# Layer 2's token mixing: the mix with the predecessor moved into the weights, products with the shifted tile, groups written out

## The chip, the cores and the metric

The kernel runs on one core of a Trainium2 chip. The metric is the device time of one execution in microseconds (us), median of three runs. Engines are named as the profile names them: PE is TensorE (PEld its weight loads), DVE VectorE, ACT ScalarE, POOL GpSimd, SP SyncE, which here only issues DMAs and clears semaphores.

## What is computed

A transformer of four layers over x of 32 batches, 128 tokens, 128 features, f32. Each layer adds a gated attention and then a gated feed-forward part, each fed with the layer norm of x. Attention differs by layer (layer 2's is wide: 16 heads of 64). The feed-forward of layers 0, 1 and 3 is a mixture of experts; that of layer 2 is token mixing:

```python
x_prev = jnp.concatenate([jnp.zeros((B, 1, C), x.dtype), x[:, :-1, :]], axis=1)
xr = mu_r * x + (1.0 - mu_r) * x_prev
xk = mu_k * x + (1.0 - mu_k) * x_prev
r = jax.nn.sigmoid(jnp.einsum('btc,dc->btd', xr, W_r))
k = jnp.einsum('btc,dc->btd', xk, W_k)
k_act = jnp.square(jax.nn.relu(k))
out = r * jnp.einsum('btc,dc->btd', k_act, W_v)
# and around it:  x = x + jnp.tanh(g_ffn[2]) * out(layernorm(x))
```

`mu_r` and `mu_k` have one value per input feature.

## The kernel before

The whole of x (`X`, tokens on the partitions) and its normalized, turned copy (`xnT`, features on the partitions, 32 x 128 tokens = 4096 columns) stay in on-chip memory. The program is a list of phases written by hand for each engine, and after each phase all five engines meet (L193: drain, count up `phase_done`, wait for all). Inside a phase the order on an engine is the order of its code, and semaphores tie the engines to each other. For layer 2 the phases are: two layer norms, wide attention, layer norm, token mixing; then layer 3's layer norm.

`layer_norm` (L275): VectorE turns the statistics into mean and variance in eight small operations (L313 to L323). GpSimd then raises the variance to the power -0.5, four batches at a time (L354), and forms the shift (L356). With these VectorE (L332) and ScalarE (L380) normalize two batches each, TensorE turns them (L369), ScalarE stores to `xnT` (L394).

`token_mix` (L2078) works through NG4 = 8 groups of four batches, 512 columns of `xnT` each; buffers and banks are double, by the parity of g. For group g:

- ScalarE writes x times (1 - mu) into `faded`, for r and for k (L2137). `mu` and `rest` = 1 - mu are columns, one value per partition; VectorE forms `rest` at the start of the phase (L2150).
- VectorE writes `mixed` = mu times x plus `faded` shifted by a token: 127 of 128 tokens of each batch in one operation for r and one for k (L2169), the first token of each batch in a small one (L2168).
- TensorE multiplies `mixed` with `wr` (L2115) and `wk` (L2116), f32.
- ScalarE applies relu to k (L2143) and the sigmoid to r (L2145); VectorE squares (L2175).
- TensorE multiplies the square with `wv` (L2126); VectorE multiplies the result with the gate and r to `y32` (L2158), called y here.
- TensorE turns y back in four transposes (L2121); VectorE adds to `X` (L2179) and takes the next norm's statistics (L2182, four of them).

A step g of the code holds on each engine work of several groups: TensorE r and k of g, transposes of g-3, value product of g-1; VectorE y of g-2, mixing of g, square of g-1, X add of g-3. Steps 0 to 3 and 8 to 10 are written out, 4 to 7 run in a loop of two turns with two steps each (L2101). The meeting at the phase's start is also where SyncE issues the loads of the next attention's weights.

Of the kernel before, what the change touches and what calls it, by code (L numbers as in the profile page):

```python
# [13 lines left out]
ALU = mybir.AluOpType  # L14
# [4 lines left out]
D = 128  # L19
# [106 lines left out]
def body(nc, A, out, B, upto, ctx):  # L126
# [1201 lines left out]
    def ffn_weights(l):  # L1328

        W_ffn.restart()  # L1330
        if l == 2:
            w = {n: W_ffn.take([D], F32) for n in ("wr", "wk", "wv")}
            w["mu"] = W_ffn.take([4], F32)
            loads = [(w[n], A[f"F2_{n}"]) for n in ("wr", "wk", "wv")] + [(w["mu"][:, 0:2], A["F2_mu"])]
            return w, loads
# [741 lines left out]

    def token_mix():  # L2078
# [4 lines left out]
        faded = work.take([2, 2, 512], F32)  # L2083
        mixed = work.take([2, 2, 512], F32)
# [4 lines left out]
        mu, rest = w["mu"][:, 0:2], w["mu"][:, 2:4]  # L2089
        mu_ready, faded_done, mixed_done, rk_ready, r_done, relu_done, sq_done, v_ready, y_done, yb_ready, x_done = (  # L2090
            phase_sem("experts", k) for k in ("mu_ready", "faded_done", "mixed_done", "rk_ready", "r_done", "relu_done",
                                    "sq_done", "v_ready", "y_done", "yb_ready", "x_done"))

        def ok(g):
            return not isinstance(g, int) or 0 <= g < NG4

        def rounds(eng, step):
            for g in range(4):
                step(g, g % 2)
            if NG4 > 4:  # L2100
                with eng.Fori(2, NG4 // 2) as r:  # L2101
                    step(2 * r, 0)
                    step(2 * r + 1, 1)
            for g in range(NG4, NG4 + 3):
                step(g, g % 2)

        def tensor(pe):
            pe.wait_ge(ffn_loaded[2], 16 * len(loads))

            def step(g, p):  # L2110
                if ok(g):
                    pe.wait_ge(mixed_done, g + 1)
                    wait(pe, r_done, g - 1)
                    wait(pe, relu_done, g - 1)
                    pe.matmul(PS[p][:], w["wr"], mixed[:, p, 0, :], start=True, stop=True)  # L2115
                    pe.matmul(PS[2 + p][:], w["wk"], mixed[:, p, 1, :], start=True, stop=True).then_inc(rk_ready, 1)  # L2116
# [12 lines left out]
        def scalar(act):  # L2129
            act.wait_ge(mu_ready, 1)  # L2130

            def step(g, p):
                if ok(g):
                    x = xnT[:, bass.ds(g * 512, 512)]
                    wait(act, mixed_done, g - 1)
                    for i in range(2):
                        last = act.activation(faded[:, p, i, :], x, ACT.Copy, scale=rest[:, i:i + 1])  # L2137
                    last.then_inc(faded_done, 1)
                if ok(g - 1):
                    q = 1 - p  # L2140
                    act.wait_ge(rk_ready, g)
                    wait(act, sq_done, g - 2)
                    act.activation(relu[:, q, :], PS[2 + q][:], ACT.Relu).then_inc(relu_done, 1)  # L2143
                    wait(act, y_done, g - 2)
                    act.activation(r_gate[:, q, :], PS[q][:], ACT.Sigmoid).then_inc(r_done, 1)  # L2145
            rounds(act, step)

        def vector(dve):
            dve.wait_ge(ffn_loaded[2], 16 * len(loads))
            dve.tensor_scalar(rest, mu, -1.0, 1.0, ALU.mult, ALU.add).then_inc(mu_ready, 1)  # L2150
            dve.wait_ge(mu_ready, 1)

            def step(g, p):
                if ok(g - 2):
                    dve.wait_ge(v_ready, g - 1)
                    dve.wait_ge(r_done, g - 1)
                    wait(dve, yb_ready, g - 4)
# [217 lines left out]
```

## Time and profile before

| | |
|---|---|
| median of three runs | 1850.63 us (1849.74 to 1851.54) |
| the profiled execution | 1850.84 us, its span 1848.8 us |
| busy: PE, DVE, ACT, POOL | 80%, 64%, 63%, 52% of the span |
| token mixing | 1353.5 to 1417.7 us of the span |
| busy in it: PE, DVE, ACT, POOL | 37.3, 36.2, 19.8, 0 us |

The span is cut by the meetings, so a phase begins on all engines at once. An engine's busy time in a phase against the phase's length tells whether one engine is the bound or whether engines wait for each other in turns. The chain of waits that the page gives covers only the last 190 us of the span, in layer 3's experts, and has no link in token mixing. A product of f32 operands stands in the trace as two records (x2), and its duration contains a tail that overlaps the next; what a product costs in a row of them is read from start to start.

### The profile page before, as it was taken

How to read it: one execution, taken by the hardware profiler on the slowest of the kernel's cores; microseconds unless marked ns; L12 is line 12 of the kernel's file. 1: busy time of each engine (PE TensorE's matmuls, PEld its weight loads, DVE VectorE, ACT ScalarE, POOL GpSimd, SP SyncE). 2: the span in 40 equal slices, each digit the busy share in tenths (PEclk: the TensorE clock that was granted, in tenths of full speed). 3: DMA queues.
4: the chain of work that ended last, by engine and by line, in shares of the span. 5: the costliest groups of instructions: out<-in, count | busy, mean ns of one | idle time of the engine just before them, and what ended most of it. 6: DMA issues, size and time to landing. Idle time of an engine off the chain costs nothing. (4 is left out here: it accounts for less than half of the span.)

```text
span 1848.8 us, 50176 instructions
## 1 busy us (share of the span) xinstructions
PE 1476.3 (80%) x17632; PEld 1032.3 (56%) x17647; DVE 1188.5 (64%) x2804; ACT 1167.2 (63%) x2291; POOL 968.9 (52%) x934
## 2 busy tenths in 40 slices
PE   4698997599975999579649999999865599945886
PEld 2366664355543666335337888888722366634664
DVE  4466764677765877466667777777545587756332
ACT  3366677455554999567657777777553499962432
POOL 3366676144444889435544444444412488964553
PEclk7899997699986999579869999999967699955999
DMA  5322220000003332010000000000002333131110
GB/s 149 81 61 62 64 60 9 6 1 1 1 14 87 96 96 60 1 46 1 5 1 3 2 3 3 3 3 3 2 7 104 90 95 94 45 92 33 43 51 16
DMA packets 75666, 73.58 MB, mean 40 GB/s; under 512 B 10580, under 2 KB 69434, under 8 KB 75204
## 3 DMA queue, kind: packets, MB, share of 16 engines
q1 hardware_dynamic: 72340, 64.50, 12.1%
q0 software_dynamic: 3120, 6.30, 1.2%
q8 instruction: 132, 2.16, 0.5%
q14 instruction: 74, 0.61, 0.1%
HBM read 40.23 MB, written 25.62 MB: 36 GB/s over the span
## 5 line engine op out<-in xcount | busy, mean ns | idle before, releaser
L1213 POOL TENSOR_TENSOR work<-work 128x512 f16<-128x512 f32 x384 | 435.3, 1161 | 151.5 <-ACT work L1051 143.7
L1125 DVE TENSOR_REDUCE work<-bank 128x4 f16<-128x512 f32 x384 | 257.3, 690 | 67.2 <-PE bank L970 64.8
L1050 ACT ACTIVATE work<-bank 128x512 f16<-128x512 f32 x384 | 242.9, 633 | 86.6 <-PE bank L982 80.0
L1051 ACT ACTIVATE work<-bank 128x512 f32<-128x512 f32 x384 | 243.8, 635 | 0.0
L785 POOL TENSOR_TENSOR work<-work 128x512 f16<-128x512 f32 x128 | 147.8, 1160 | 177.4 <-ACT work L652 176.2
L1633 POOL TENSOR_TENSOR work<-work 128x512 f16<-128x512 f32 x112 | 129.8, 1161 | 188.8 <-ACT work L1627 187.7
L1571 PE MATMUL bank<-xnT,stacks 128*128 128x512 f16 x744 | 189.1, 384 | 6.8 <-DVE work L1645 4.0
L970 PE MATMUL bank<-stacks 128*128 128x512 f16 x384 | 149.6, 392 | 31.2 <-DMA stacks<-in_k_rows 21.2
L997 PE MATMUL bank<-stacks,work 128*128 128x9 f16 x1536 | 152.5, 168 | 8.7 <-POOL work L1213 6.7
L354 POOL TENSOR_TENSOR ln_small<-ln_small,minus_half 128x4 f32<-128x4 f32 x72 | 73.6, 1023 | 148.7 <-DVE ln_small L323 148.7
L982 PE MATMUL bank<-work,stacks 128*128 128x128 f16 x1536 | 150.7, 221 | 1.0 <-ACT work L1051 0.4
L999 PE MATMUL bank<-stacks,work 128*128 128x9 f16 x1536 | 151.4, 167 | 0.0
L998 PE MATMUL bank<-stacks,work 128*128 128x9 f16 x1536 | 151.4, 167 | 0.0
L982 PEld LDWEIGHTS bank<-work,stacks 128*128 128x128 f16 x1536 | 113.6, 98 | 66.2 <-ACT work L1051 12.8
L997 PEld LDWEIGHTS bank<-stacks,work 128*128 128x128 f16 x1536 | 131.7, 96 | 30.6 <-issue 24.9
L1620 ACT ACTIVATE work<-bank 128x512 f32<-128x512 f32 x160 | 95.5, 598 | 83.1 <-PE bank L1571 82.7
L1571 PEld LDWEIGHTS bank<-xnT,stacks 128*128 128x128 f16 x744 | 100.9, 138 | 72.2 <-DVE work L1645 10.0
L369 PE MATMUL bank<-ident_f,work 128*128 128x128 f32 x256 | 70.2, 431 | 85.8 <-ACT work L380 64.6
L998 PEld LDWEIGHTS bank<-stacks,work 128*128 128x128 f16 x1536 | 125.0, 96 | 19.3 <-issue 18.6
L1571 PE MATMUL bank<-work,stacks 128*128 128x512 f16 x480 | 127.9, 379 | 9.0 <-ACT work L1615 4.1
L1655 DVE TENSOR_TENSOR work<-work,bank 128x512 f32<-128x512 f32 x152 | 104.2, 686 | 33.1 <-ACT work L1620 22.8
L721 DVE SCALAR_TENSOR_TENSOR stacks<-bank,stacks 128x512 f16<-128x512 f32 x128 | 87.6, 685 | 58.4 <-ACT stacks L663 58.1
(283 smaller groups left out, 3907.5 us busy)
## 6 DMA issues: line engine op xcount, KB each, us to landing
heads<-work SPq DMA_DIRECT2D x144, 128.0 KB, 2.4
stacks<-heads SPq DMA_DIRECT2D x192, 96.0 KB
work<-ctxT SPq DMA_DIRECT2D x24, 256.0 KB, 3.5
X<-in_x SPq DMA_DIRECT2D x4, 512.0 KB, 6.7
stacks<-in_ctx SPq DMA_DIRECT2D x4, 512.0 KB, 6.3
W_ffn<-in_F_up SPq DMA_DIRECT2D x1, 2048.0 KB, 7.6
W_ffn<-in_F_down SPq DMA_DIRECT2D x1, 2048.0 KB, 11.7
rows<-X SPq DMA_DIRECT2D x1, 2048.0 KB, 8.8
```

The source lines that it names most:

```text
L785: pool.tensor_tensor(Plo[:, n % 4, :], P32[:, n % 4, :], Phi[:, n % 4, :], ALU.subtract).then_inc(s["plo_pool"], 1)
L970: pe.matmul(ps[:].rearrange("p (h k) -> p h k", h=4), Q[par][:, quad, tok], K[par][:, quad, :, tok], start=not masked, stop=True, skip_gro ...
L982: last = pe.matmul(ps[:, 128 * j:128 * j + 128], K[par][:, quad, j, tok], Q_max[:, bp, quad, :], start=not masked, stop=True, skip_group_c ...
L997: pe.matmul(dst, hi, V[par][:, kk, 0, h, :], start=True, stop=False, skip_group_check=True)
L998: pe.matmul(dst, hi, V[par][:, kk, 1, h, :], start=False, stop=False, skip_group_check=True)
L999: last = pe.matmul(dst, lo, V[par][:, kk, 0, h, :], start=False, stop=True, skip_group_check=True)
L1050: act.activation(Phi[:, quad, :], ps[:], ACT.Exp, scale=scale)
L1051: act.activation(P32[:, quad, :], ps[:], ACT.Exp, scale=scale).then_inc(s["exp_done"], 1)
L1125: dve.tensor_reduce(dst, PS[quad % 2][:].rearrange("p (h k) -> p h k", h=4), AX, ALU.max).then_inc(s["max_done"], 1)
L1213: pool.tensor_tensor(Plo[:, quad, :], P32[:, quad, :], Phi[:, quad, :], ALU.subtract).then_inc(s["plo_pool"], 1)
L1571: last = pe.matmul(dst, a(x), b(y), start=(start and i == 0), stop=(stop and i == 2))
L1633: eng.tensor_tensor(hid16[:, t % NH, 1, :], hid[:, t % 3, :], hid16[:, t % NH, 0, :], ALU.subtract).then_inc(lo_dve if lo_on_dve[t] else l ...
```

## The change

`mixed_weights` is new. It makes four weight tiles of 128 x 128, in a new tile `mixed` beside the weights: `wr` times mu, `wr` times 1 - mu, and the same for `wk`. It runs on GpSimd, merged ahead of the layer norm's own GpSimd code in the phase before token mixing. In `token_mix` nothing is mixed any more: `mixed_product` multiplies the first of a pair with x and adds, in the same bank, the product of the second with x shifted by one token, written to tokens 1 to 127 of each of the four batches. `faded`, `mixed` (the tile of tokens), and their semaphores go. The eight groups and three closing steps are all written out. The steps are also arranged anew: relu and sigmoid of g stand on ScalarE in step g (before in g+1), VectorE has square of g, y of g-1, X add of g-3, in this order; on TensorE k comes ahead of r.

```diff
@@ -1331,6 +1331,7 @@
         if l == 2:
             w = {n: W_ffn.take([D], F32) for n in ("wr", "wk", "wv")}
             w["mu"] = W_ffn.take([4], F32)
+            w["mixed"] = W_ffn.take([2, 2, D], F32)
             loads = [(w[n], A[f"F2_{n}"]) for n in ("wr", "wk", "wv")] + [(w["mu"][:, 0:2], A["F2_mu"])]
             return w, loads
         n, E = TILES[l], EXPERTS[l]
@@ -2075,45 +2076,59 @@
 
         return dict(tensor=tensor, scalar=scalar, vector=vector, gpsimd=gpsimd)
 
+    mix_step = sem("mix_step")
+
+    def mixed_weights():
+
+
+        w, loads = ffn_weights(2)
+        mu, rest = w["mu"][:, 0:2], w["mu"][:, 2:4]
+
+        def gpsimd(pool):
+            pool.wait_ge(ffn_loaded[2], 16 * len(loads))
+            pool.tensor_scalar(rest, mu, -1.0, 1.0, ALU.mult, ALU.add).then_inc(mix_step, 1)
+            pool.wait_ge(mix_step, 1)
+            for i, name in enumerate(("wr", "wk")):
+                pool.tensor_scalar(w["mixed"][:, i, 0, :], w[name], mu[:, i:i + 1], None, ALU.mult)
+                last = pool.tensor_scalar(w["mixed"][:, i, 1, :], w[name], rest[:, i:i + 1], None, ALU.mult)
+            last.then_inc(mix_step, 1)
+        return dict(gpsimd=gpsimd)
+
     def token_mix():
 
 
         w, loads = ffn_weights(2)
         work.restart()
-        faded = work.take([2, 2, 512], F32)
-        mixed = work.take([2, 2, 512], F32)
         r_gate = work.take([2, 512], F32)
         relu = work.take([2, 512], F32)
         squared = work.take([2, 512], F32)
         y32 = work.take([2, 512], F32)
-        mu, rest = w["mu"][:, 0:2], w["mu"][:, 2:4]
-        mu_ready, faded_done, mixed_done, rk_ready, r_done, relu_done, sq_done, v_ready, y_done, yb_ready, x_done = (
-            phase_sem("experts", k) for k in ("mu_ready", "faded_done", "mixed_done", "rk_ready", "r_done", "relu_done",
-                                    "sq_done", "v_ready", "y_done", "yb_ready", "x_done"))
+        rk_ready, r_done, relu_done, sq_done, v_ready, y_done, yb_ready, x_done = (
+            phase_sem("experts", k) for k in ("rk_ready", "r_done", "relu_done", "sq_done", "v_ready", "y_done", "yb_ready", "x_done"))
 
         def ok(g):
-            return not isinstance(g, int) or 0 <= g < NG4
+            return 0 <= g < NG4
 
         def rounds(eng, step):
-            for g in range(4):
+            for g in range(NG4 + 3):
                 step(g, g % 2)
-            if NG4 > 4:
-                with eng.Fori(2, NG4 // 2) as r:
-                    step(2 * r, 0)
-                    step(2 * r + 1, 1)
-            for g in range(NG4, NG4 + 3):
-                step(g, g % 2)
 
         def tensor(pe):
-            pe.wait_ge(ffn_loaded[2], 16 * len(loads))
+            pe.wait_ge(mix_step, 2)
+
+            def mixed_product(i, ps, g):
+                x = xnT[:, 512 * g:512 * g + 512]
+                pe.matmul(ps[:], w["mixed"][:, i, 0, :], x, start=True, stop=False, skip_group_check=True)
+                by_batch = ps[:].rearrange("p (b t) -> p b t", b=4)
+                return pe.matmul(by_batch[:, :, 1:128], w["mixed"][:, i, 1, :], x.rearrange("p (b t) -> p b t", b=4)[:, :, 0:127],
+                                 start=False, stop=True, skip_group_check=True)
 
             def step(g, p):
                 if ok(g):
-                    pe.wait_ge(mixed_done, g + 1)
+                    wait(pe, relu_done, g - 1)
                     wait(pe, r_done, g - 1)
-                    wait(pe, relu_done, g - 1)
-                    pe.matmul(PS[p][:], w["wr"], mixed[:, p, 0, :], start=True, stop=True)
-                    pe.matmul(PS[2 + p][:], w["wk"], mixed[:, p, 1, :], start=True, stop=True).then_inc(rk_ready, 1)
+                    mixed_product(1, PS[2 + p], g)
+                    mixed_product(0, PS[p], g).then_inc(rk_ready, 1)
                 if ok(g - 3):
                     pe.wait_ge(y_done, g - 2)
                     wait(pe, x_done, g - 4)
@@ -2127,59 +2142,34 @@
             rounds(pe, step)
 
         def scalar(act):
-            act.wait_ge(mu_ready, 1)
-
             def step(g, p):
                 if ok(g):
-                    x = xnT[:, bass.ds(g * 512, 512)]
-                    wait(act, mixed_done, g - 1)
-                    for i in range(2):
-                        last = act.activation(faded[:, p, i, :], x, ACT.Copy, scale=rest[:, i:i + 1])
-                    last.then_inc(faded_done, 1)
+                    act.wait_ge(rk_ready, g + 1)
+                    wait(act, sq_done, g - 1)
+                    act.activation(relu[:, p, :], PS[2 + p][:], ACT.Relu).then_inc(relu_done, 1)
+                    wait(act, y_done, g - 1)
+                    act.activation(r_gate[:, p, :], PS[p][:], ACT.Sigmoid).then_inc(r_done, 1)
+            rounds(act, step)
+
+        def vector(dve):
+            def step(g, p):
+                if ok(g):
+                    dve.wait_ge(relu_done, g + 1)
+                    wait(dve, v_ready, g - 1)
+                    dve.tensor_tensor(squared[:, p, :], relu[:, p, :], relu[:, p, :], ALU.mult).then_inc(sq_done, 1)
                 if ok(g - 1):
                     q = 1 - p
-                    act.wait_ge(rk_ready, g)
-                    wait(act, sq_done, g - 2)
-                    act.activation(relu[:, q, :], PS[2 + q][:], ACT.Relu).then_inc(relu_done, 1)
-                    wait(act, y_done, g - 2)
-                    act.activation(r_gate[:, q, :], PS[q][:], ACT.Sigmoid).then_inc(r_done, 1)
-            rounds(act, step)
-
-        def vector(dve):
-            dve.wait_ge(ffn_loaded[2], 16 * len(loads))
-            dve.tensor_scalar(rest, mu, -1.0, 1.0, ALU.mult, ALU.add).then_inc(mu_ready, 1)
-            dve.wait_ge(mu_ready, 1)
-
-            def step(g, p):
-                if ok(g - 2):
-                    dve.wait_ge(v_ready, g - 1)
-                    dve.wait_ge(r_done, g - 1)
-                    wait(dve, yb_ready, g - 4)
-                    dve.scalar_tensor_tensor(y32[:, p, :], PS[4 + p][:], gates[:, 6:7], r_gate[:, p, :], ALU.mult, ALU.mult).then_inc(y_done, 1)
-                if ok(g):
-                    x = xnT[:, bass.ds(g * 512, 512)]
-                    xs = x.rearrange("p (b t) -> p b t", b=4)
-                    dve.wait_ge(faded_done, g + 1)
-                    wait(dve, rk_ready, g - 1)
-                    for i in range(2):
-                        m = mixed[:, p, i, :].rearrange("p (b t) -> p b t", b=4)
-                        f = faded[:, p, i, :].rearrange("p (b t) -> p b t", b=4)
-
-                        dve.tensor_scalar(m[:, :, 0:1], xs[:, :, 0:1], mu[:, i:i + 1], None, ALU.mult)
-                        last = dve.scalar_tensor_tensor(m[:, :, 1:128], xs[:, :, 1:128], mu[:, i:i + 1], f[:, :, 0:127], ALU.mult, ALU.add)
-                    last.then_inc(mixed_done, 1)
-                if ok(g - 1):
-                    q = 1 - p
-                    dve.wait_ge(relu_done, g)
-                    wait(dve, v_ready, g - 2)
-                    dve.tensor_tensor(squared[:, q, :], relu[:, q, :], relu[:, q, :], ALU.mult).then_inc(sq_done, 1)
+                    dve.wait_ge(v_ready, g)
+                    dve.wait_ge(r_done, g)
+                    wait(dve, yb_ready, g - 2)
+                    dve.scalar_tensor_tensor(y32[:, q, :], PS[4 + q][:], gates[:, 6:7], r_gate[:, q, :], ALU.mult, ALU.mult).then_inc(y_done, 1)
                 if ok(g - 3):
                     dve.wait_ge(yb_ready, g - 2)
-                    xs = X[:, bass.ds((g - 3) * 4, 4), :]
+                    xs = X[:, (g - 3) * 4:(g - 3) * 4 + 4, :]
                     dve.tensor_tensor(xs, xs, PS[7 - p][:].rearrange("p (b d) -> p b d", b=4), ALU.add).then_inc(x_done, 1)
                     dve.wait_ge(x_done, g - 2)
                     for k in range(4):
-                        dve.bn_stats(stats[:, bass.ds((g - 3) * 4 + k, 1), :], X[:, bass.ds((g - 3) * 4 + k, 1), :])
+                        dve.bn_stats(stats[:, (g - 3) * 4 + k, :], X[:, (g - 3) * 4 + k, :])
             rounds(dve, step)
 
         return dict(tensor=tensor, scalar=scalar, vector=vector)
@@ -2258,6 +2248,8 @@
             if l != 2:
                 first, others = split_weights(l)
                 norm = merge(merge(first, norm), others)
+            if l == 2:
+                norm = merge(mixed_weights(), norm)
             if l == 3:
                 norm = merge(norm, biases_in_parts())
             phases.append(norm)
```

On TensorE, at the place of group 3 of token mixing. Before (L2115 and L2116 are r and k of group 3 with the mixed tile, L2121 the transposes of group 0, L2126 the value product of group 2, then the loop starts):

```order
L2126 MATMUL bank5<-work,W_ffn 128x512 [waits experts_sq_done]
L2115 MATMUL bank1<-work,W_ffn 128x512 [waits experts_relu_done,experts_r_done,experts_mixed_done]
L2116 MATMUL bank3<-work,W_ffn 128x512
L2121 MATMUL bank6<-ident_f,work 128x128 [waits experts_y_done]
L2121 MATMUL bank6<-ident_f,work 128x128 x3
L2126 MATMUL bank4<-work,W_ffn 128x512 [waits experts_y_done,experts_sq_done]
L2101 UNCONDITIONAL_BRANCH
L2101 ISA
```

Now (L2121 and L2123 are the product with x and the one with shifted x, first for k, then for r; L2136 are the transposes, L2141 the value product):

```order
L2141 MATMUL bank5<-work,W_ffn 128x512 [waits experts_sq_done]
L2121 MATMUL bank3<-xnT,W_ffn 128x512 [waits experts_r_done,experts_relu_done]
L2123 MATMUL bank3<-xnT,W_ffn 128x4x127
L2121 MATMUL bank1<-xnT,W_ffn 128x512
L2123 MATMUL bank1<-xnT,W_ffn 128x4x127
L2136 MATMUL bank6<-ident_f,work 128x128 [waits experts_y_done]
L2136 MATMUL bank6<-ident_f,work 128x128 x3
L2141 MATMUL bank4<-work,W_ffn 128x512 [waits experts_y_done,experts_sq_done]
```

Two products have become four in a row, and the wait for the mixed tile is gone from them; what they wait for is that ScalarE has read the banks two groups back.

On VectorE, one step with all its parts. Before, step 3 (L2158 is y of group 1, L2168 and L2169 the mixing of group 3, L2175 the square of group 2, L2179 and L2182 X add and statistics of group 0):

```order
L2158 SCALAR_TENSOR_TENSOR work<-bank5,gates,work 128x512 [waits experts_r_done,experts_v_ready]
L2168 TENSOR_SCALAR work<-xnT,W_ffn 128x4 [waits experts_rk_ready,experts_faded_done]
L2169 SCALAR_TENSOR_TENSOR work<-xnT,W_ffn,work 128x4x127
L2168 TENSOR_SCALAR work<-xnT,W_ffn 128x4
L2169 SCALAR_TENSOR_TENSOR work<-xnT,W_ffn,work 128x4x127
L2175 TENSOR_TENSOR work<-work 128x512 [waits experts_v_ready,experts_relu_done]
L2179 TENSOR_TENSOR X<-X,bank6 128x512 [waits experts_yb_ready]
L2182 BN_STATS stats<-X 128x6 [waits experts_x_done]
L2182 BN_STATS stats<-X 128x6 x3
```

Now, step 6 (L2159 is the square of group 6, L2165 y of group 5, L2169 and L2172 X add and statistics of group 3):

```order
L2159 TENSOR_TENSOR work<-work 128x512 [waits experts_v_ready,experts_relu_done]
L2165 SCALAR_TENSOR_TENSOR work<-bank5,gates,work 128x512 [waits experts_yb_ready,experts_r_done,experts_v_ready]
L2169 TENSOR_TENSOR X<-X,bank7 128x512 [waits experts_yb_ready]
L2172 BN_STATS stats<-X 128x6 [waits experts_x_done]
L2172 BN_STATS stats<-X 128x6 x3
```

The mixing has gone from between y and the square; y now stands behind the square of the following group.

On GpSimd, the head of the layer norm ahead of token mixing, as it is now (L785 belongs to wide attention, L2089 forms 1 - mu, L2092 and L2093 the four weight tiles, L354 and L356 are the norm's first power and shift):

```order
L785 TENSOR_TENSOR work<-work 128x512 [waits att_pv_done,att_exp_done] x21
L2089 ISA
L2089 TENSOR_SCALAR W_ffn<-W_ffn 128x2 [waits ffn_loaded2,phase_done]
L2092 TENSOR_SCALAR W_ffn<-W_ffn 128x128 [waits mix_step]
L2093 TENSOR_SCALAR W_ffn<-W_ffn 128x128
L2092 TENSOR_SCALAR W_ffn<-W_ffn 128x128
L2093 TENSOR_SCALAR W_ffn<-W_ffn 128x128
L354 TENSOR_TENSOR ln_small<-ln_small,minus_half 128x4 [waits ln_dve]
L356 TENSOR_TENSOR ln_small<-ln_small 128x4 [waits ln_pow]
```

Before, L354 followed L785 directly; it now stands behind five operations, whose operands were loaded two phases earlier.

## Rows read from the trace of the kernel before

**Rows 1.** Windows, token mixing: us, engines busy (instructions), TensorE's granted clock, DMA share, GB/s.
```profile
1353.50:1417.70 64.20, 37.30 (x80) 15.76 (x80) 36.19 (x89) 19.83 (x33) 0.00 (x0) 0.78 0.02 4
```

**Rows 2.** Waits in token mixing: engine line waited for, total us, times, longest.
```profile
ACT work L2143 <- PE bank L2116: 36.2, 7, 6.7
PE bank L2115 <- DVE work L2169: 22.6, 7, 4.2
```

**Rows 3.** Timeline: start, us, engine, line, operation, count, [idle <-releaser]; last full turn.
```profile
1404.43 0.73 DVE L2158 SCALAR_TENSOR_TENSOR work<-bank,gates,work 128x512 f32<-128x512 f32 x1
...
1406.80 1.12 PE L2115 MATMUL bank<-work,W_ffn 128*128 128x512 f32 x2 [3.43 <-DVE work L2169]
...
1407.76 1.02 PE L2116 MATMUL bank<-work,W_ffn 128*128 128x512 f32 x2
...
1408.62 0.60 PE L2121 MATMUL bank<-ident_f,work 128*128 128x128 f32 x4
...
1409.05 1.02 PE L2126 MATMUL bank<-work,W_ffn 128*128 128x512 f32 x2
...
1409.39 0.69 DVE L2179 TENSOR_TENSOR X<-X,bank 128x512 f32 x1 [2.05 <-PE bank L2121]
...
1411.21 0.75 DVE L2158 SCALAR_TENSOR_TENSOR work<-bank,gates,work 128x512 f32<-128x512 f32 x1
```

**Rows 4.** Timeline, first products of token mixing; windows in wide attention.
```profile
1357.08 2.05 PE L2115 MATMUL bank<-work,W_ffn 128*128 128x512 f32 x2 [4.22 <-DVE work L2169]
...
1360.62 1.04 PE L2115 MATMUL bank<-work,W_ffn 128*128 128x512 f32 x2
...
1361.50 1.02 PE L2116 MATMUL bank<-work,W_ffn 128*128 128x512 f32 x2
...
956.00:958.00 2.00, 2.00 (x23) 2.00 (x21) 1.38 (x2) 0.63 (x2) 2.00 (x3) 0.53 0.04 8
...
984.00:1300.00 316.00, 314.44 (x5742) 267.68 (x5743) 244.41 (x557) 239.67 (x500) 145.79 (x139) 1.00 0.01 3
```

**Rows 5.** Timeline on VectorE, tail of token mixing.
```profile
1411.88 0.68 DVE L2175 TENSOR_TENSOR work<-work 128x512 f32<-128x512 f32 x1
...
1413.98 0.73 DVE L2158 SCALAR_TENSOR_TENSOR work<-bank,gates,work 128x512 f32<-128x512 f32 x1
1414.63 0.68 DVE L2179 TENSOR_TENSOR X<-X,bank 128x512 f32<-128x512 f32 x1
...
1416.13 0.67 DVE L2179 TENSOR_TENSOR X<-X,bank 128x512 f32<-128x512 f32 x1
1416.84 0.87 DVE L2182 BATCH_NORM_STATS2 stats<-X 128x6 f32<-128x128 f32 x4
```

**Rows 6.** Timeline, wide attention on TensorE: accumulating f32 products, and pieces of 65 columns.
```profile
1335.28 2.05 PE L616 MATMUL bank<-W_att,W_ffn 128*128 128x128 f32 x16 [0.67 <-ACT W_ffn L676]
...
1322.10 0.19 PE L599 MATMUL bank<-stacks,work 128*128 128x65 f16 x1
1322.13 0.19 PE L600 MATMUL bank<-stacks,work 128*128 128x65 f16 x1
```

**Rows 7.** Timeline, start of the norm and start of token mixing.
```profile
1338.11 0.22 DVE L313 TENSOR_TENSOR ln_small<-stats 128x32 f32<-128x32 f32 x1
...
1339.46 1.02 POOL L354 TENSOR_TENSOR ln_small<-ln_small,minus_half 128x4 f32<-128x4 f32 x1 [9.80 <-DVE ln_small L323]
...
1353.55 0.17 DVE L2150 TENSOR_SCALAR W_ffn<-W_ffn 128x2 f32<-128x2 f32 x1 [2.72 <-ACTq L195]
```

**Rows 8.** Groups (xcount | busy us, mean ns) and timeline, GpSimd and VectorE, layer 3's norm.
```profile
L1741 POOL TENSOR_SCALAR b_part<-b_part,gateT 128x128 bf16<-128x128 bf16 x3 | 1.8, 605 | 0.1
L1723 POOL TENSOR_SCALAR b_rows<-b_rows 128x128 f32<-128x128 f32 x1 | 0.5, 518 | 0.0
...
1647.70 2.44 DVE L332 TENSOR_SCALAR work<-X,ln_small 128x128 f32<-128x128 f32 x2
1647.77 2.23 POOL L1721 MEMSET W_att<- 128x2560 f32 x1
```

## Prediction

> **What bounds the kernel now.** The page first: 1848.8 us of span, TensorE busy 80%, no engine near full. The change touches one phase out of many, and phases are closed by a meeting of all engines, so what it is worth is read from that phase and from the layer norm ahead of it. [rows 1] are the stretch of token mixing, 1353.5 to 1417.7. No engine is full: TensorE 37.3 of 64.2 us, VectorE 36.2, ScalarE 19.8, GpSimd idle, and the granted clock is 0.78 on average. [rows 2] say who waits for whom: ScalarE 36.2 us for the key product (L2116), TensorE 22.6 us for the mixed tile (L2169); and in [rows 3] VectorE waits for the turned result (L2121). That is a ring, not a bound engine. [rows 3] are one turn of it: VectorE writes the output product, then mixes two tiles (four operations), only then can TensorE start (1406.80), and VectorE waits for TensorE's turned result, queued behind those two products (1409.39). From y at 1404.43 to the next y at 1411.21 are 6.8 us at the full clock. Such a ring has idle stretches of TensorE, and with them the mean clock of 0.78: where it has fallen, a product takes about 1.8 us instead of 0.9 [rows 4] and the turn is longer.
>
> **What goes.** Per group: two ScalarE copies with a scale (L2137), four VectorE operations (L2168, L2169), and with them the whole wait of TensorE on VectorE. VectorE keeps square 0.68, y 0.73, X add 0.68 and statistics 0.87, together 3.0 us a group [rows 5]; ScalarE keeps two operations (relu and sigmoid).
>
> **What comes on TensorE.** Two products become four per group: key with x and with shifted x, gate the same. The order also changes: relu, square and the value product of a group all have a full turn of TensorE's other work to hide in. Value product g-1 follows r and k of g, and the transposes are two groups behind. Its waits therefore fall due late: square g-1 is ready about 1.4 us after k and r of g-1 end, while TensorE has 3.4 us of the next four products in front of it. So I take TensorE as running without a gap, and it is the bound: 4.7 us a group (5 x 0.86 + 0.43 below) against VectorE's 3.0.
>
> Price of one f32 product of 512 columns at the full clock: from start to start, L2116 at 1407.76 to L2121 at 1408.62 is 0.86 us; four transposes 0.43 us (1408.62 to 1409.05) [rows 3]. The rows' durations (1.02) hold a tail of 0.16 that overlaps the next. The shifted product has 508 columns, written as four pieces one column off; no row of before shows one in f32. From below its bound is the same 0.86 (0.85 by columns). From above: L616 adds eight f32 products of 128 columns into one bank, 16 records in 2.05 us, with no pause for accumulating, and L599 to L601 write pieces of 65 columns, every other one at an odd column, 0.03 us apart, which is 65 columns at full rate [rows 6]. I take 0.86 because those are the nearest rows; a factor of two or three stays as a rival.
>
> Until the last group's four products have ended, TensorE runs 32 products, 6 value products and 4 sets of transposes: 38 x 0.86 + 4 x 0.43 = 34.4 us.
>
> **The clock.** Token mixing starts at 1.2 GHz: in before the first product is at 1357.08, the third at 1360.62, 1.77 us each, the fourth 0.88 us later: about 3.6 us at the low level. At the other dense start after a norm, wide attention's, the window 956 to 958 still has 0.53, some 4 us into it [rows 4]. Of such a stretch half is lost: 1.9 us. After that TensorE never idles, so nothing lets the clock fall; in wide attention, 314.4 of 316 us busy, it is 1.00 throughout [rows 4]. Bounds: 0 (clock already up) and 3.5 us (a stretch of 7).
>
> **Head and tail.** Head 0.1 us: the first products need only the weights, made a phase earlier (before: 3.5 us from 1353.55 to 1357.08, gone). After the last product, counted from its end (0.16 later than its slot): relu at +0.04, square at +0.65, y of group 6 at +1.35 (its value product ends at +1.3), and then VectorE works through the operations of before's tail [rows 5]: y 0.65 from start to start (1413.98 to 1414.63), X add with its statistics 1.50 (1414.63 to 1416.13), the last pair 1.58 to its end. So X 4 at +2.0, y 7 at +3.5, X 5 at +4.15, X 6 at +5.65, X 7 at +7.15, the end at 8.8 us. Transposes and the value product of 7 lie beside it.
>
> New phase: 0.1 + 34.4 + 1.9 + 0.2 + 8.8 = 45.4 us. Old: 1353.55 to 1417.71 [rows 5, 7], 64.2 us. **Gain 18.8 us.**
>
> **The weights' mixing on GpSimd.** Five operations stand at the head of the layer norm's GpSimd queue, ahead of the power for group 0 (L354), on which the first normalization waits [rows 7]; GpSimd has nothing to do before (9.80 us idle before L354), so it can start with the phase, at about 1338.1 as VectorE does. A 128x128 f32 tensor_scalar on it took 0.52 us, in bf16 with a column operand 0.61 [rows 8]. So, with 0.3 us estimated for the two-column operation and its semaphore, 0.3 + 4 x 0.53 = 2.4 us, to 1340.5, where L354 began at 1339.46: 1.0 us late. And two of L332 on VectorE took 2.44 us beside a GpSimd memset of 2.23 that started inside them, and both ended together [rows 8]: one engine held the other up. Here VectorE's eight small operations (1.3 us from 1338.11) lie beside GpSimd's five. Bounds of the delay: 0 (the four at half the row's 0.52, which hides them beside VectorE's chain) and 2.4 (both in full one behind the other). I take 1.6 us, in the middle; the norm's groups follow each other at the pace of ScalarE and GpSimd, so the delay stays to the end.
> The Trainium skill ("SBUF — State Buffer", Who interferes with whom) calls this an exclusive lock of VectorE and GpSimd, held for a whole instruction. The trace agrees, with the 2.44 us. By the rule alone I would take the end at 2.4 us, 0.8 more.
>
> Three semaphores fewer to clear (SP, hidden), and the loop's branches gone: nothing. The next attention's weights are issued as the phase starts and wanted when the next norm starts, now at about 1400.
>
> **Sum:** -18.8 + 1.6 = -17.2 us. The profiled execution took 1850.84 us, 0.2 above the median of 1850.63; forecast against the median 1833.4 us.
>
> **Rivals.**
> *A, the shifted product is slow, and the kernel slower than before.* The four pieces start one f32 column into the bank and read x at pieces of 127. If writing or reading them holds the array up by a factor f, 16 products cost 16 x 0.86 x (f - 1). It decides from f = 2.25, 1.1 us more each; at f = 3 it is +27.5, 1861 us. For it: no such f32 row. Against: [rows 6]. 3%. With f between 1.2 and 2 the time is 1836 to 1847: 6%.
> The Trainium skill ("SBUF — State Buffer", in the part on Door 1) says that PSUM lines hold two f32 and that any non-contiguous PSUM pattern significantly slows matmuls. That is rival A. L599's odd pieces speak against it here, though each of them is contiguous, and no run here shows four pieces in one instruction.
> *B, the clock.* If the stream stayed at 1.2 GHz, TensorE would need 68.8 us, the phase 78, the kernel 1866 us. Against: the f32 products at 1360.62 came 0.88 us apart after 3.6 us of such products [rows 4]. 3%.
> *C, the stream has gaps* (the change doesn't do all it says): each product pays what the first of a run pays (1406.80 to 1407.76, 0.96 us), because a weight load isn't hidden. +38 x 0.1 = 3.8: 1837 us. For: the first of each run shows it. Against: the second doesn't [rows 3]. 10%.
> *D, VectorE becomes the bound:* 3.0 us a group against 4.7; it would need half as much again. Under 1%, in C.
>
> **How the numbers follow.** Forecast 78%, C 10, A mild 6, A hard 3, B 3. Around the forecast: clock -1.9 to +1.6, norm -1.5 to +0.8, runs and later phases' clock about 1 either way. They won't all fall together: 1829 to 1837; with C and the mildest of A up to 1840, which leaves the rest of A, B and a little of each end outside. A measurement here tells 0.2% (3.7 us) from nothing. Faster by more: 78 + 10 + 6, less 1 for the end of A: 0.93. Slower: 0.06. Same: 0.01.
>
> **What would show it.** Token mixing some 45 us long; TensorE's windows full from its first microsecond and the clock 1.00 from about 4 us on; 4.7 us from one group's first product to the next; ScalarE and VectorE waiting for TensorE, TensorE for nobody; shifted products 0.86 us from start to start; L354's first start some 3.0 us after the phase's, not 1.4; the norm 1 to 2 us longer. Wrong would be: a shifted product above 1 us (A), windows at 0.50 past the second group (B), TensorE's idle time named before value products or transposes (C, D), or GpSimd's operations above 0.8 us each.

## The result and the profile after

| | before | after |
|---|---|---|
| median | 1851.09 us (4 runs) | 1833.76 us (1832.90 to 1835.97, 4 runs) |
| ratio | | 0.9906, 95% interval 0.9891 to 0.9921 |
| profiled execution (span) | 1850.84 (1848.8) us | 1834.16 (1832.2) us |
| norm, from first L313 to first work of token mixing | 15.4 us | 16.8 us |
| token mixing | 64.2 us | 46.1 us |
| both, from L313 to the next norm's L313 | 79.7 us | 63.0 us |

The windows of after in token mixing, 4 us each (columns as in [rows 1]), and the whole phase. They answer to [rows 1].

```profile
1354.00:1358.00 4.00, 3.29 (x7) 1.85 (x8) 0.00 (x0) 1.13 (x2) 0.00 (x0) 0.50 0.16 46
1358.00:1362.00 4.00, 4.00 (x6) 1.54 (x5) 0.00 (x0) 0.00 (x0) 0.00 (x0) 0.56 0.10 20
1362.00:1366.00 4.00, 4.00 (x11) 1.72 (x10) 0.69 (x1) 2.71 (x4) 0.00 (x0) 1.00 0.00 0
...
1390.00:1394.00 4.00, 4.00 (x14) 2.05 (x13) 2.17 (x7) 0.81 (x2) 0.00 (x0) 1.00 0.00 0
1394.00:1398.00 4.00, 2.38 (x12) 1.05 (x10) 3.95 (x9) 0.28 (x1) 0.00 (x0) 1.00 0.00 0
...
1355.70:1401.90 46.20, 41.22 (x112) 19.42 (x112) 22.87 (x56) 10.08 (x17) 0.00 (x0) 0.91 0.02 6
```

From 1362 to 1394 TensorE is busy 4.00 of 4 us in every window and the granted clock is 1.00; VectorE never has more than 2.9 of 4 us there. The first windows stand at 0.50 and 0.56. At the end TensorE is done and VectorE full: the tail.

Who waits for whom in the same phase, against [rows 2]:

```profile
ACT work L2149 <- PE bank L2123: 28.5, 8, 6.7
DVE work L2159 <- ACT work L2149: 25.7, 8, 10.1
...
PE bank L2136 <- DVE X L2169: 1.8, 2, 1.5
```

L2149 is relu, L2159 the square: ScalarE and VectorE wait for TensorE. The 22.6 us in which TensorE waited for the mixed tile are gone; all that it waits for is 1.8 us in the tail.

The timeline of one step, group 4 to group 5, where the kernel before had [rows 3]:

```profile
1375.42 1.02 PE L2121 MATMUL bank<-xnT,W_ffn 128*128 128x512 f32 x2
...
1376.28 1.01 PE L2123 MATMUL bank<-xnT,W_ffn 128*128 128x508 f32 x2
...
1377.13 1.02 PE L2121 MATMUL bank<-xnT,W_ffn 128*128 128x512 f32 x2
...
1378.84 0.60 PE L2136 MATMUL bank<-ident_f,work 128*128 128x128 f32 x4
...
1380.14 1.02 PE L2121 MATMUL bank<-xnT,W_ffn 128*128 128x512 f32 x2
```

From one group's first product to the next: 4.72 us. The shifted products (L2123, 508 columns) take 0.85 us from start to start, the others 0.86. The start of the phase, against [rows 4], and of the norm ahead of it, against [rows 7]:

```profile
1338.99 0.21 DVE L313 TENSOR_TENSOR ln_small<-stats 128x32 f32<-128x32 f32 x1
1339.00 0.26 POOL L2089 TENSOR_SCALAR W_ffn<-W_ffn 128x2 f32<-128x2 f32 x1 [8.44 <-DVEq L195]
...
1339.36 0.61 POOL L2092 TENSOR_SCALAR W_ffn<-W_ffn 128x128 f32<-128x128 f32 x1
...
1340.35 0.26 DVE L323 TENSOR_SCALAR ln_small<-ln_small 128x32 f32<-128x32 f32 x1
1340.54 0.59 POOL L2092 TENSOR_SCALAR W_ffn<-W_ffn 128x128 f32<-128x128 f32 x1
...
1341.68 1.02 POOL L354 TENSOR_TENSOR ln_small<-ln_small,minus_half 128x4 f32<-128x4 f32 x1
...
1355.78 2.08 PE L2121 MATMUL bank<-xnT,W_ffn 128*128 128x512 f32 x2 [0.71 <-ACTq L195]
...
1357.65 1.90 PE L2123 MATMUL bank<-xnT,W_ffn 128*128 128x508 f32 x2
...
1359.35 1.92 PE L2121 MATMUL bank<-xnT,W_ffn 128*128 128x512 f32 x2
...
1361.05 1.26 PE L2123 MATMUL bank<-xnT,W_ffn 128*128 128x508 f32 x2
...
1362.15 1.02 PE L2121 MATMUL bank<-xnT,W_ffn 128*128 128x512 f32 x2
```

L354 starts 2.69 us after the norm's first operation, before 1.35. The first three products come 1.87, 1.70 and 1.70 us apart, the clock rises within the fourth.

### The profile page after: what moved, and what is told of

Read it like the earlier page. It is cut to its first block and busy times, and to the rows that moved or that the text cites. A ratio compares the mean times of both kernels' runs of the same rounds, so it can differ in the third digit from the quotient of the medians.

```text
span 1832.2 us, 50102 instructions
## 1 busy us (share of the span) xinstructions
PE 1478.6 (81%) x17664; PEld 1035.8 (57%) x17679; DVE 1175.0 (64%) x2771; ACT 1156.9 (63%) x2275; POOL 970.9 (53%) x939
## 5 line engine op out<-in xcount | busy, mean ns | idle before, releaser
L785 POOL TENSOR_TENSOR work<-work 128x512 f16<-128x512 f32 x128 | 147.6, 1158 | 177.6 <-ACT work L652 176.5
L354 POOL TENSOR_TENSOR ln_small<-ln_small,minus_half 128x4 f32<-128x4 f32 x72 | 73.7, 1023 | 121.2 <-DVE ln_small L323 121.2
```

Of the source, the lines that this page charges most:

```text
L785: pool.tensor_tensor(Plo[:, n % 4, :], P32[:, n % 4, :], Phi[:, n % 4, :], ALU.subtract).then_inc(s["plo_pool"], 1)
```

## Experiments

Each row gives the median, the ratio to the kernel before with its interval, and from the profiled execution the length of norm and token mixing together (L313 to L313). The last number is the sharper one for a cause in these two phases: the rest of the program moves by 1 to 2 us from one execution to the next. It comes from one profile of each kernel; the change has two, and both gave 63.0.

| kernel | median us | ratio | both phases us |
|---|---|---|---|
| the change, run again | 1833.80 | 0.9904 (0.9889 to 0.9920) | 63.0 |
| unroll_only | 1851.12 | 0.9996 (0.9986 to 1.0006) | 77.3 |
| order_only | 1832.36 | 0.9895 (0.9878 to 0.9911) | 59.2 |
| weights_only | 1834.58 | 0.9911 (0.9895 to 0.9928) | 62.7 |
| no_shifted | 1820.44 | 0.9831 (0.9814 to 0.9847) | 49.4 |
| mix_early | 1832.52 | 0.9887 (0.9870 to 0.9905) | 60.7 |
| warm | 1830.79 | 0.9879 (0.9861 to 0.9897) | 59.8 |
| lag_two | 1834.49 | 0.9899 (0.9881 to 0.9916) | 62.2 |
| all_three | 1829.26 | 0.9875 (0.9857 to 0.9894) | 57.9 |
| order_warm | 1829.32 | 0.9875 (0.9860 to 0.9891) | 58.8 |
| hybrid | 1824.73 | 0.9849 (0.9835 to 0.9862) | 54.0 |
| hybrid_plus | 1823.21 | 0.9840 (0.9827 to 0.9854) | 52.0 |

**The change again**, as a control beside the last three.

> The changed kernel once more, on the same chip as the next three. Theory and rival alike: 0.990 to 0.992 of the kernel before; norm and token mixing together 63 us.

It came out at 63.0 us and 0.9904.

**The groups written out, alone.**

```diff
-            for g in range(4):
-                step(g, g % 2)
-            if NG4 > 4:
-                with eng.Fori(2, NG4 // 2) as r:
...
-            for g in range(NG4, NG4 + 3):
+            for g in range(NG4 + 3):
                 step(g, g % 2)
```

> The kernel before with its eight groups written out, nothing else changed. Theory (the gain comes from TensorE no longer waiting for the mixed tile): no change, 1850 to 1852 us, token mixing 64 us long as before. Rival (the loop's branches and registers cost time in each turn): up to 4 us faster, with shorter gaps between the groups.

0.9996: no change that the medians show; the interval leaves room for 2.6 us. Its profile has 77.3 us instead of 79.7 in the two phases, within the rival's 4 us. With one profile of either kernel it stays open whether the branches cost something or the clock fell and rose at other places. Of the 17 us this part of the change holds 2.6 at most.

**The order, alone.** Unmixed weights, the tile mixed by ScalarE and VectorE as before, but in another place: in step g VectorE mixes the tile of g+1, then squares g, then writes y of g-1. ScalarE is moved alike, and the groups are written out.

```diff
-                if ok(g - 2):
-                    dve.wait_ge(v_ready, g - 1)
...
-                if ok(g):
-                    x = xnT[:, bass.ds(g * 512, 512)]
+                if ok(g + 1):
+                    x = xnT[:, bass.ds((g + 1) * 512, 512)]
...
-                    dve.wait_ge(faded_done, g + 1)
-                    wait(dve, rk_ready, g - 1)
+                    dve.wait_ge(faded_done, g + 2)
+                    wait(dve, rk_ready, g)
...
-                if ok(g - 1):
-                    q = 1 - p
-                    dve.wait_ge(relu_done, g)
+                if ok(g):
+                    dve.wait_ge(relu_done, g + 1)
...
+                if ok(g - 1):
+                    q = 1 - p
+                    dve.wait_ge(v_ready, g)
```

> The kernel before, written out, with the mixing kept on ScalarE and VectorE but in another order: the tile of group g+1 is mixed in step g, ahead of square g, y of g-1 and X add of g-3; relu and sigmoid of g in step g. Ring theory: what cost time was that TensorE waited for a tile mixed behind y, and VectorE for transposes queued behind that tile's products. Order alone then breaks it, and VectorE becomes the bound with its 36 us of work: token mixing 43 to 49 us, kernel 1831 to 1837 us, about as fast as the change. Rival (the mixing's 1.7 us a group stays on the path whatever the order): token mixing 58 us or more, kernel above 1844 us.

Ring theory holds, and further than the prediction had gone: 1832.4 us, no slower than the change, and the two phases are 3.8 us shorter than the change's, 1.3 of them in the norm, where no weights are mixed. Two steps of its VectorE and TensorE (L2157 mixes, L2168 is y, L2109 the first product, L2120 the value product), and a window:

```profile
1381.39 0.74 DVE L2168 SCALAR_TENSOR_TENSOR work<-bank,gates,work 128x512 f32<-128x512 f32 x1
...
1383.67 0.74 DVE L2157 SCALAR_TENSOR_TENSOR work<-xnT,W_ffn,work 128x508 f32<-128x508 f32 x1
...
1385.25 1.12 PE L2109 MATMUL bank<-work,W_ffn 128*128 128x512 f32 x2 [1.05 <-DVE work L2157]
1385.72 0.74 DVE L2168 SCALAR_TENSOR_TENSOR work<-bank,gates,work 128x512 f32<-128x512 f32 x1
...
1384.00:1388.00 4.00, 2.95 (x11) 1.45 (x10) 3.96 (x11) 1.97 (x5) 0.00 (x0) 1.00 0.00 0
```

VectorE is busy 3.96 of 4 us, and y follows y after 4.33 us. TensorE waits 1.05 us for the tile and is no bound. The tile is ready earlier not because it is cheaper but because nothing late stands ahead of it on VectorE.

**The weights, alone**: the change with the steps of the kernel before on ScalarE and VectorE.

```diff
-                if ok(g):
-                    act.wait_ge(rk_ready, g + 1)
+                if ok(g - 1):
+                    act.wait_ge(rk_ready, g)
...
-                    dve.wait_ge(v_ready, g)
+                if ok(g - 2):
+                    dve.wait_ge(v_ready, g - 1)
```

> The changed kernel with mixed weights and the shifted products, but relu, sigmoid, square and y in the steps of the kernel before (one step later on ScalarE, y of g-2 ahead of square g-1 on VectorE). Theory (TensorE is the bound once it has no tile to wait for): TensorE's stream stays without a gap, token mixing 46 to 48 us, kernel 1833 to 1836 us. Rival (the new order is what brings it): token mixing 55 us or more, kernel above 1842 us.

1834.6 us, the phases 62.7 us: as the change. Its products follow each other as there: 4.71 us a group.

```profile
1374.97 1.02 PE L2121 MATMUL bank<-xnT,W_ffn 128*128 128x512 f32 x2
...
1379.68 1.02 PE L2121 MATMUL bank<-xnT,W_ffn 128*128 128x512 f32 x2
```

So either edit alone breaks the ring, and the two don't add: the first leaves TensorE as the bound, the other VectorE.

**Without the shifted products.** Leaves out the predecessor's share of r and k.

```diff
-                pe.matmul(ps[:], w["mixed"][:, i, 0, :], x, start=True, stop=False, skip_group_check=True)
-                by_batch = ps[:].rearrange("p (b t) -> p b t", b=4)
-                return pe.matmul(by_batch[:, :, 1:128], w["mixed"][:, i, 1, :], x.rearrange("p (b t) -> p b t", b=4)[:, :, 0:127],
-                                 start=False, stop=True, skip_group_check=True)
+                return pe.matmul(ps[:], w["mixed"][:, i, 0, :], x, start=True, stop=True)
```

> The changed kernel without the 16 shifted products, so the predecessor's share is left out of r and k. Theory (TensorE is the bound): they are worth 16 x 0.86 = 13.7 us at most; VectorE has 3.0 us a group and TensorE then 3.0 too, so part of it comes back as waits: token mixing 33 to 37 us, kernel 1820 to 1825 us. Rival (token mixing is bound by the chain from product to y, not by TensorE's work): less than 5 us gained, above 1829 us.

13.3 us less in the median, 13.6 in the phases: all of the 16 x 0.86 = 13.7. The waits that were expected to bring part of it back did not come; token mixing took 32.5 us, not 33 to 37. A group takes 3.02 us (r and k stand as one record of four), and VectorE, with the same 3.0 us of work, hardly gets in the way:

```profile
1369.39 1.88 PE L2121 MATMUL bank<-xnT,W_ffn 128*128 128x512 f32 x4
...
1372.41 1.88 PE L2121 MATMUL bank<-xnT,W_ffn 128*128 128x512 f32 x4
...
1356.50:1389.16 32.66, 27.63 (x80) 13.28 (x80) 22.87 (x56) 10.08 (x17) 0.00 (x0) 0.87 0.03 8
```

**The weights mixed earlier.**

```diff
-            phases.append(wide_attention(l) if l == 2 else narrow_attention(l))
+            phases.append(merge(wide_attention(l), mixed_weights()) if l == 2 else narrow_attention(l))
...
-            if l == 2:
-                norm = merge(mixed_weights(), norm)
```

> The changed kernel with the five GpSimd operations moved from the head of the norm to the end of GpSimd's code in wide attention, where it was idle for 8.4 us. Theory (they delay the norm's first power by 1.3 us and that stays to the norm's end): norm 15.4 us as before, 1.3 us faster than the change, about 1832.4 us. Rival (the norm is longer for another reason, or the operations hold up VectorE in attention's end): no gain.

The norm is 15.5 us again, 1.3 us less; the phases together lost 2.4, of which the other 1.1 is token mixing itself (45.0 us), by a clock that rose sooner (its first three products took 4.45 us, 1355.86 to 1360.31, and in the change 5.27, 1355.78 to 1361.05). GpSimd's rows there:

```profile
1331.99 0.19 POOL L2089 TENSOR_SCALAR W_ffn<-W_ffn 128x2 f32<-128x2 f32 x1
...
1334.04 0.60 POOL L2093 TENSOR_SCALAR W_ffn<-W_ffn 128x128 f32<-128x128 f32 x1
1341.72 1.04 POOL L354 TENSOR_TENSOR ln_small<-ln_small,minus_half 128x4 f32<-128x4 f32 x1 [7.09 <-DVE ln_small L323]
```

Here the five operations take 2.65 us from first start to last end; at the head of the norm, beside VectorE's chain, it was 2.7 to the start of L354. The four multiplications took 0.59 to 0.61 us in both, and in the change the first two, beside VectorE's chain, as much as the last two, with VectorE idle: GpSimd was not held up in them. The small L2089 took 0.26 us instead of 0.19. VectorE was held up a little: its chain L313 to L323 took 1.62 us in after, 1.29 in before and 1.30 here.

**The clock kept up in the norm.** Two added f16 products a group, results unused.

```diff
                 last.then_inc(ln_turned, 1)
+                if warm:
+                    for _ in range(2):
+                        pe.matmul(PS[4][:], ident_h[:], max_rows[:, 0:4, :].rearrange("p a t -> p (a t)"), start=True, stop=True)
```

> The changed kernel with two added f16 products of 512 columns, whose results are not used, behind each group's transposes in the norm ahead of token mixing. Theory (token mixing begins at 1.2 GHz only because TensorE did transposes with pauses before): the granted clock rises within the norm, the first three products take 0.86 us from start to start instead of 1.8, token mixing 43.3 to 44 us instead of 46.1, kernel 1830.5 to 1832 us. Rival (added products delay the norm by as much, or the clock stays low): no gain or slower, 1833 to 1838 us.

The clock rises in the middle of the norm, and token mixing begins at 2.4 GHz (L2124, L2126 are its products):

```profile
1356.47 1.12 PE L2124 MATMUL bank<-xnT,W_ffn 128*128 128x512 f32 x2 [0.28 <-ACTq L195]
1357.44 1.01 PE L2126 MATMUL bank<-xnT,W_ffn 128*128 128x508 f32 x2
...
1344.00:1348.00 4.00, 2.69 (x11) 2.12 (x12) 1.84 (x6) 3.12 (x7) 3.76 (x8) 0.50 0.00 0
1348.00:1352.00 4.00, 3.49 (x20) 2.14 (x19) 1.87 (x6) 3.63 (x9) 3.77 (x7) 0.86 0.04 8
...
1356.00:1360.00 4.00, 3.72 (x10) 1.63 (x10) 0.00 (x0) 0.39 (x1) 0.00 (x0) 1.00 0.26 66
```

Token mixing takes 43.3 us, 2.8 less; the norm is 16.4 us, not longer but 0.4 shorter. The medians, 1830.8 us against the change's 1833.8, agree, but the intervals of their ratios just overlap; it is the phases that show the gain. With transposes alone, in the change, the norm's clock stayed at 0.50:

```profile
1348.00:1352.00 4.00, 3.21 (x12) 2.15 (x12) 1.87 (x6) 3.59 (x8) 3.63 (x7) 0.50 0.02 6
```

**A lag of two** for transposes, X add and statistics.

```diff
-                if ok(g - 3):
-                    pe.wait_ge(y_done, g - 2)
+                if ok(g - 2):
+                    pe.wait_ge(y_done, g - 1)
...
-                if ok(g - 3):
-                    dve.wait_ge(yb_ready, g - 2)
+                if ok(g - 2):
+                    dve.wait_ge(yb_ready, g - 1)
```

> The changed kernel with transposes, X add and statistics two groups behind instead of three. Theory (the tail of 8.8 us behind the last product is VectorE's queue of one y and four pairs of X add and statistics, while it waits for TensorE in every turn before): one pair moves into the turns, token mixing 1.5 us shorter, about 44.6 us, kernel about 1832.3 us. Rival (the transposes, one group closer to their y, make TensorE wait): a gap ahead of each set, no gain or slower.

Neither: the phases are 0.8 us shorter, not 1.5, and the median (1834.5) shows no gain. TensorE has no gap, the tail is 1.3 us shorter (last product's end at 1394.77 to 1402.2, 7.4 us), but a fifth set of transposes, 0.43 us, now stands ahead of the last products.

```profile
1393.76 1.01 PE L2123 MATMUL bank<-xnT,W_ffn 128*128 128x508 f32 x2
...
1394.61 0.60 PE L2136 MATMUL bank<-ident_f,work 128*128 128x128 f32 x4
...
1401.35 0.87 DVE L2172 BATCH_NORM_STATS2 stats<-X 128x6 f32<-128x128 f32 x4
```

**All three.**

> The three edits of mixing early, warm clock and lag of two together. If they are independent, the gains add up: 1.3 + 2.5 + 1.5 = 5.3 us, about 1828.5 us. If the clock's rise is lost or hidden behind VectorE's tail: 1830 to 1831 us.

1829.3 us, 57.9 us in the phases: 5.1 less than the change. Singly they had given 2.4, 3.3 and 0.8, together 6.5; the first of these contained 1.1 of the clock, which the second takes too. The 5.4 that are left add up, but for 0.3.

**The reordered kernel with the clock kept up.**

> The reordered kernel (mixing kept on ScalarE and VectorE) with the norm's two added products. Theory (its first groups ran at 1.2 GHz: clock 0.85 on average): 1.5 to 2.5 us faster than the reordered kernel, norm and token mixing together 57 to 58 us, kernel 1829 to 1831 us. Rival (TensorE stands idle for its first 3.5 us there, so the clock has fallen again, or VectorE is the bound): no gain, 59 us.

The phases: 58.8 against 59.2 us, the rival's result. The clock is 1.00 in the norm's last windows, then TensorE stands idle for 3.5 us at the start, and the windows from 1356 have 0.63, 0.94, 0.91 and 0.66. The median, 1829.3, fell where the theory had put it. But the medians of the two, 1829.3 and 1832.4, come from different comparisons, with overlapping intervals; whether 3 us lie elsewhere stays open.

**The mixing divided.** The gate product with mixed weights and shifted tile, the key product with a tile mixed ahead; `hybrid_plus` adds the two edits of mixing early and clock.

```diff
-                    mixed_product(1, PS[2 + p], g)
-                    mixed_product(0, PS[p], g).then_inc(rk_ready, 1)
+                    mixed_product(0, PS[p], g)
+                    pe.wait_ge(mixed_done, g + 1)
+                    pe.matmul(PS[2 + p][:], w["wk"], mixed[:, p, :], start=True, stop=True).then_inc(rk_ready, 1)
```

> Only the gate product uses mixed weights and the shifted tile; the key product uses a tile mixed by ScalarE and VectorE one group ahead. Theory (change and reordering alone are bound by different engines, TensorE 4.7 us a group and VectorE 4.3 to 4.6): dividing the mixing gives TensorE 4 x 0.86 + 0.43 = 3.9 and VectorE 3.0 + 0.8 = 3.8 us a group; norm and token mixing together 56 to 58 us against 63 for the change, kernel 1827 to 1829 us. Rival (two engines equally full make each other wait): 4.5 us a group or more, kernel 1832 us or more.

> The divided kernel with the weights mixed at the end of wide attention and the norm's two added products that keep the clock up. Theory: another 0.3 us in the norm and 2 to 2.5 us by the clock: norm and token mixing together 54 to 55 us, kernel 1824 to 1826 us. Rival (VectorE is the bound there, so a quicker TensorE gains nothing): within 1 us of the divided kernel.

1824.7 us: faster than the change and than the reordered kernel, 9 us below the change with intervals apart. The gain was expected too small: 54.0 us in the phases, not 56 to 58. The norm is 1.0 us shorter than the change's, and the low clock at the start cost some 1.1 us less (last section). One group takes 3.86 us (L2125 is the group's first product), with both engines near full:

```profile
1378.57 1.02 PE L2125 MATMUL bank<-xnT,W_ffn 128*128 128x512 f32 x2
...
1382.43 1.02 PE L2125 MATMUL bank<-xnT,W_ffn 128*128 128x512 f32 x2
...
1374.00:1378.00 4.00, 4.00 (x14) 1.95 (x13) 3.73 (x10) 1.83 (x5) 0.00 (x0) 1.00 0.00 0
1378.00:1382.00 4.00, 4.00 (x13) 1.91 (x12) 3.70 (x10) 1.83 (x5) 0.00 (x0) 1.00 0.00 0
```

The plus kernel has 52.0 us in the phases, 2.0 less, and 1823.2 us (0.9840). Its interval overlaps the divided kernel's (0.9849), so the phases alone show it, and less than the 2.3 to 2.8 expected.

## Why the prediction was right

Forecast 1833.4 us, range 1829 to 1840; measured 1833.8. Term by term, from the profiled execution:

| term | forecast | measured |
|---|---|---|
| head | 0.1 us | 0.0 (first product at 1355.78, as the phase begins) |
| 38 products, 4 sets of transposes at full clock | 34.4 | 34.3 (30.84 from 1362.15 to 1392.99, and four products of 0.86) |
| start at 1.2 GHz | 1.9 | 2.9 (6.37 for the first four products instead of 3.43) |
| tail with latency | 0.2 + 8.8 | 0.16 + 8.7 |
| token mixing | 45.4 | 46.1 |
| norm | +1.6 | +1.3 |
| sum | -17.2 | -16.7 in the two phases; -16.6 in the span; -17.3 in the medians |

- **The ring** was read rightly, and that TensorE would be the bound without it: without the shifted products the whole 13.7 us came off. What the prediction did not see is that the change's first half, the mixing's removal, was not needed for it. It costed the new order only as cover for the later waits; alone, it does as much (order_only).
- **What the ring cost** is more than its waits, and the prediction had no need to say how much. The turn of 6.8 us in [rows 3] is one at the full clock. In a turn of the kernel before such as this one, at 0.50, it is 4.43 us from the first product to the value product, where [rows 3] have 2.25 (1406.80 to 1409.05):

```profile
1389.17 2.08 PE L2115 MATMUL bank<-work,W_ffn 128*128 128x512 f32 x2 [3.43 <-DVE work L2169]
...
1391.04 1.92 PE L2116 MATMUL bank<-work,W_ffn 128*128 128x512 f32 x2
...
1392.74 1.06 PE L2121 MATMUL bank<-ident_f,work 128*128 128x128 f32 x4
...
1393.60 1.61 PE L2126 MATMUL bank<-work,W_ffn 128*128 128x512 f32 x2
```

  Over the five turns from 1366.32 to 1402.34 this adds up to 7 us, an estimate from these starts. So of the 18 us that token mixing lost, more than a third may be the clock that fell in the ring's waits; no run here held the clock up in the kernel before, so this share is not shown.
- **The shifted product** at the plain one's 0.86 us: measured 0.85, and 0.86 for the plain one. Rival A falls. The Trainium skill ("SBUF — State Buffer", Door 1) has non-contiguous PSUM patterns slow matmuls significantly; this pattern, four pieces of 127, did not.
- **The clock** was mis-sized: the loss was 2.9 us and not 1.9, a stretch of about 5.8 us and not 3.8. The upper bound of 3.5 held it. The size differs between kernels: mix_early and the divided kernel lost 1.9 and 1.8 at the same place. That the stream would then hold 1.00 was right; rival B falls.
- **Rival C** falls: no product in the stream paid the 0.96 us of a first one.
- **The norm's delay** was nearly right for a wrong reason. The four multiplications followed each other after 0.58 us, not 0.53, and the first operation took 0.37 with its semaphore, not 0.3: together 2.69, and this makes the 1.3; VectorE did not hold the multiplications up. The forecast had 1.0 of GpSimd's own and 0.6 for the lock. Some of VectorE's operations were longer beside GpSimd's: four took 0.26 to 0.32 us instead of 0.17 to 0.19, a fifth (L319) kept its 0.19. The Trainium skill's exclusive lock ("SBUF — State Buffer", Who interferes with whom), held for a whole instruction, does not show in these rows: VectorE's L321 began and ended, 1340.03 to 1340.35, inside GpSimd's multiplication of 1339.96 to 1340.55. Taking both in full one behind the other, 2.4, would have been 1.1 us too much.
- **The total** came closer than its terms, and that is luck: the clock was 1.0 us short, the norm 0.3 too long, the two phases gave 0.5 less than forecast, and the median is off by 0.4 where single executions of one kernel lie 3 us apart.

## What to carry to other kernels

When two engines wait for each other in a ring, look first for the operation that stands behind a late one in its engine's order without needing it: moving it one group ahead gave here what rewriting the arithmetic gave. Removing work from an engine that isn't the bound only pays by the wait that it ends, and whatever takes its place is priced at the new bound; when order and arithmetic each leave another engine full, divide the work between them (3.9 us a group instead of 4.7 and 4.3). And a phase that started TensorE after a stretch of transposes paid here for the low clock, 1.8 to 2.9 us: the cost is read from the spacing of the first products.

## What the runs showed of the hardware

- The stretch at 1.2 GHz after the same start differed: in after, in its second profile, in weights_only and in lag_two it held three products and part of the fourth (2.9 us lost), in mix_early only two (1.9), and in the divided kernel one and most of the second (1.8). What decides it no run shows. The divided kernel's:

```profile
1355.78 2.08 PE L2125 MATMUL bank<-xnT,W_ffn 128*128 128x512 f32 x2 [0.71 <-ACTq L195]
...
1357.65 1.77 PE L2127 MATMUL bank<-xnT,W_ffn 128*128 128x508 f32 x2
...
1359.26 1.02 PE L2136 MATMUL bank<-work,W_ffn 128*128 128x512 f32 x2
...
1360.12 1.02 PE L2125 MATMUL bank<-xnT,W_ffn 128*128 128x512 f32 x2
```

- Two f16 products of 512 columns a group among the norm's transposes took the clock from 0.50 to 1.00 within the norm; the transposes alone had left it at 0.50.
- A matmul whose output is four pieces of 127 f32 columns, each starting one column off and added to the bank's content, ran at the rate of an unbroken one: 0.85 us for 508 columns, 0.86 for 512.
